# Two convolutions with group norms on one core: who issues the loads of x, and when

### Which function is being tuned?

```python
# layer 0: group norm, then a 3x3 convolution with weights mixed per image by a softmax
pooled = gn(x).mean(axis=(2, 3))
routing = softmax(pooled @ fc_w.T + fc_b)
kernels = einsum('bn,noihw->boihw', routing, w_experts)
x = x + conv3x3(pad(gn(x), reflect), kernels) + bias
# layer 1: group norm, quantization by the greatest value of all, 3x3 convolution of integers
v = gn(x)
scale_input = max(abs(v)) / 128
x_q = round(clip(v / scale_input, -127, 127))
x = x + conv3x3(x_q, weight_int8) * (scale_input * scale_weight) + bias1
```

### What was edited?

ScalarE's queue issues the loads of x of the next image, and the small load of its end rows, both chunks of a pair together, after it has waited for the convolution of the pair's odd chunk and before it evacuates that chunk. The sync queue keeps the 8 stores of each chunk; the first loads of the kernel (image 0 and four chunks of image 1) and the reloads of mid behind the last image stay there too. Before, the sync queue issued in the order: store of the even chunk, load, store of the odd chunk, load.

```diff
@@ sync queue
                 def image(b, odd, left):
                     for d in range(KC // 2):
                         store(b, d, 0)
-
-                        for c in (2 * d, 2 * d + 1):
-                            if c % 2 == 0:
-                                sp.wait_ge(conv_done, 12 * KC * b + 24 * (d + 1))
-                            if left > 1 or (left == 1 and c < KC - LEAD):
-                                if c < KC - LEAD:
-                                    load_x(b + 1, c + LEAD, 1 - odd)
-                                else:
-                                    load_x(b + 2, c - (KC - LEAD), odd)
-                                    if c == KC - 1:
-                                        load_ends(b + 2, odd)
-                            elif left == 0:
+                        if left == 0:
+
+                            sp.wait_ge(conv_done, 12 * KC * b + 24 * (d + 1))
+                            for c in (2 * d, 2 * d + 1):
                                 if c < 2:
                                     sp.wait_ge(mid_out[c], SENT * (KC // 2 + 1))
                                 sp.dma_start(xs[:, c, 0:CW], mid_chunks[c]).then_inc(first_in, 16)
-                            if c % 2 == 0:
-                                store(b, d, 1)
+                        store(b, d, 1)
@@ ScalarE
+                def load_x(b, i, odd):
+                    act.wait_ge(x_in[i % RING], 16 * (b * (KC // RING) + (i // RING + 1)))
+                    act.sem_inc(load_turn, 1)
+                    c = chunk_of(i)
+                    act.dma_start(xs[:, slot_of(c, odd), :], x[b, c]).then_inc(x_in[i % RING], 16)
+
+                def loads(b, d, odd, left):
+
+                    act.wait_ge(conv_done, 12 * KC * b + 24 * (d + 1))
+                    for c in (2 * d, 2 * d + 1):
+                        if c < KC - LEAD:
+                            load_x(b + 1, c + LEAD, 1 - odd)
+                        elif left > 1:
+                            load_x(b + 2, c - (KC - LEAD), odd)
+                            if c == KC - 1:
+                                act.dma_start(ends_x[:, odd, :, :], ends[b + 2]).then_inc(ends_in[odd], 16)
+
...
                     for k in range(KC):
                         if left > 0 and k == KC - 2:
                             exponentials(b + 1)
+                        if k % 2 and left > 0:
+                            loads(b, k // 2, odd, left)
                         evacuate(b, k, odd)
```

More of the change, by code:

```diff
@@ L210, in load_x @@
                     sp.wait_ge(x_in[i % RING], 16 * (b * (KC // RING) + (i // RING + 1)))
-                    sp.sem_inc(load_turn, 1)
                     c = chunk_of(i)
```

### What does the profiler show before the change?

The page is one execution under the profiler, slowest core; times in us unless marked ns, Lnnn a source line. Parts: engine busy times, 40 slices in busy tenths (PEclk is TensorE's granted clock), DMA queues, the critical chain, the costliest instruction groups (busy, mean ns, idle before and its releaser), DMA issues.

```text
span 3410.1 us, 112690 instructions
## 1 busy us (share of the span) xinstructions
PE 2871.4 (84%) x46406; PEld 1081.3 (32%) x46406; DVE 2561.9 (75%) x2775; ACT 1581.6 (46%) x1057; POOL 134.0 (4%) x438
## 2 busy tenths in 40 slices
PE   2898898888898888888899968888888888888887
PEld 1333333333333333333333323332222222223222
DVE  7666676666666676676676439999989888988887
ACT  1554555554554554555555544444333333333332
POOL 1000000000000000000000000000000000000000
PEclk9999999999999999999999989999999999999999
DMA  8988898898898898888888767999999999999998
GB/s 306 297 284 263 276 292 266 276 286 260 286 303 272 277 297 262 273 277 288 272 280 297 241 212 300 421 426 406 392 389 391 378 381 381 389 383 382 380 381 325
DMA packets 276853, 1086.81 MB, mean 319 GB/s; under 512 B 45648, under 2 KB 45648, under 8 KB 178128
## 3 DMA queue, kind: packets, MB, share of 16 engines
q1 hardware_dynamic: 276432, 1080.84, 89.5%
HBM read 543.79 MB, written 536.87 MB: 317 GB/s over the span
## 4 chain that ended last, share of the span: by engine, by line
issue 49%; DMA 18%; PE 16%; DVE 9%; POOL 3%; ACT 3%; SPq 1%; DVEq 0%; POOLq 0%; ACTq 0%
DMA xs<-mid 16%; PE acc L559 5%; PE acc L465 5%; DVE xs L799 4%; PE acc L446 4%; DVE y L784 3%; ACT y L412 2%; PE acc L574 1%; PE acc L564 1%; POOL rstd L310 1%; DMA xs<-in_x 1%; POOL diff L305 1%; DVE bn L602 1%; SPq L273 1%; SPq L237 0%
## 5 line engine op out<-in xcount | busy, mean ns | idle before, releaser
L602 DVE BATCH_NORM_STATS2 bn<-xs 128x6 f32<-128x512 f32 x1024 | 631.3, 681 | 522.5 <-DMA xs<-in_x 521.1
L465 PE MATMUL acc<-xs,w 32*32 32x512 f32 x24480 | 925.5, 600 | 94.1 <-PE acc L465 51.4
L412 ACT ACTIVATE y<-xs,q_bias,q_scale 128x2048 f32 x256 | 536.5, 2096 | 837.8 <-DMA xs<-mid 735.5
L559 PE MATMUL acc<-xs,w 128*128 128x512 bf16 x3072 | 741.7, 392 | 168.5 <-DVE xs L799 159.6
L376 ACT ACTIVATE y<-acc,y_bias 128x2048 f32<-128x2048 f32 x256 | 503.6, 1967 | 738.4 <-PE acc L465 395.8
L446 PE MATMUL acc<-xs,w 64*32 64x512 f32 x12192 | 785.5, 624 | 39.8 <-issue 39.4
L799 DVE SCALAR_TENSOR_TENSOR xs<-acc,out_scale,xs 128x1024 f32 (+1 forms) x512 | 641.5, 1279 | 45.3 <-PE acc L574 42.8
L676 DVE TENSOR_REDUCE maxs<-squared 128x2048 f32 (+1 forms) x256 | 581.9, 2273 | 86.2 <-ACT squared L381 76.2
L465 PEld LDWEIGHTS acc<-xs,w 32*32 32x32 f32 x24480 | 396.7, 103 | 607.1 <-issue 537.4
L381 ACT ACTIVATE squared<-y,minus_mean 128x2048 f32<-128x2048 f32 x256 | 513.0, 2004 | 34.1 <-ACT y L376 7.0
L559 PEld LDWEIGHTS acc<-xs,w 128*128 128x128 bf16 x3072 | 285.7, 100 | 622.3 <-issue 308.7
(11 more groups left out here) (91 smaller groups left out, 435.7 us busy)
## 6 DMA issues: line engine op xcount, KB each, us to landing
xs<-in_x SPq DMA_DIRECT2D x256, 1028.0 KB, 8.1
mid<-y SPq DMA_DIRECT2D x2048, 128.0 KB, 4.3
xs<-mid SPq DMA_DIRECT2D x256, 1024.0 KB, 14.3
out<-xs SPq DMA_DIRECT2D x256, 1024.0 KB, 12.4
ends_x<-in_ends SPq DMA_DIRECT2D x16, 257.0 KB, 8.3
squared<-in_w_int SPq DMA_DIRECT2D x1, 864.0 KB, 4.8
cst<-in_consts SPq DMA_DIRECT2D x1, 440.0 KB, 4.7
we<-in_w_experts SPq DMA_DIRECT2D x1, 288.0 KB, 12.0
```

The source lines that it names most:

```text
L412: nc.scalar.activation(y[:, u % 2, :], xs[:, j * RING + u, 0:CW], ACT.Identity, scale=q_scale[:, bass.ds(b, 1)], bias=q_bias[:, bass.ds(b, ...
L465: made = nc.tensor.matmul(acc[quadrant((2 * i + 1 + q) % G), at:at + W], w32[quadrant(r), odd, (3 + dx) * T:(4 + dx) * T], rows[:, dx:dx + W],
L559: nc.tensor.matmul(acc[:, at(a)], w8[:, (3 * a + dx) * P:(3 * a + dx + 1) * P], far(a)[:, dx:dx + W], start=(dx == 0), stop=(dx == 2))
L602: last = nc.vector.bn_stats(bn[:, odd, i * G + a, :], rows[:, a, 1:W + 1])
```

### How fast was the old version?

| | us |
|---|---|
| median of 3 runs | 3400.11 |
| the profiled execution, its own time | 3411.88 |
| its span | 3410.1 |
| PE busy | 2871.4 (84%) |
| DVE busy | 2561.9 (75%) |
| ACT busy | 1581.6 (46%) |
| queue 1 (all loads and stores), share of 16 engines | 89.5% |

### Faster or slower?

Faster: a run takes 1.2% less time than it did.

The changed kernel takes 3358.29 us (median of 4 runs, 3355.38 to 3366.21) against 3394.74 us for the kernel before in the same comparison: a ratio of 0.9877, 95% interval 0.9841 to 0.9914, or 42 us less (29 to 54 us). The profiled execution took 3359.9 us, its span is 3358.1 us.

A forecast was written before the change was run, and what follows sets the result against it. The prediction took TensorE to set the first layer's pace, held up by the sync queue, with DMA close to full. Its terms: 3400 - 60 - 80 + 40 = 3300 us, range 3200 to 3415.

The forecast's parts named there:

- its surest gain: At the image's end: the last load for the next image's statistics issued earlier, all 60 us of TensorE's wait taken off.
- TensorE sets the pace, the sync queue holds it up: First layer: TensorE busy 1496 of 1700 us; the sync queue, issuing almost without a gap, delays two things TensorE needs.
- the two things named: The last load for the next image's statistics, about 60 us, and ScalarE's waits for stores of y, about 160 us.
- The last load for the statistics comes earlier; 60 us off: Image's end: ScalarE would issue this load some 8 us earlier, more than the mean wait of 4 us; 60 us off.
- Stores without loads between them go out sooner, so ScalarE waits less for landings; 80 us off: First layer: ScalarE waits about 160 us for stores of y to land; half, 80 us, taken off.
- Two issues ahead of each odd evacuation; 40 us on: Odd chunks: two load issues, some 2 us a pair, mostly hidden behind TensorE's even chunk; 40 us put on the path.
- DMA is close to full and leaves at most an eighth: First layer: DMA engines 87% busy, so at most an eighth to win; hence half, 80 us, of the store waits.
- The strongest way to the other side: Odd chunk's store lands later beside two loads; 1 us more in 128 pairs, about 3530 us; slower by over 0.5%: 0.19.

### Why was the prediction right in direction and wrong in size?

The time fell by 42 us where 100 were forecast; it lies inside the range of 3200 to 3415 us. The main cause of the measured outcome has two sides. TensorE went through mid-image faster, 73.6 instead of 77.2 us for eleven chunks, some 50 us over 14 images. At the image's end, where the forecast wanted its surest gain, nothing was won (45.7 us after, 45.4 before), because ScalarE's own queue set the two loads beside the store of the even chunk. That store then landed 7.3 us after its issue instead of 4.4, each even evacuation waited for such a landing, and TensorE waited for the late evacuations: 108.6 us in 14 images, 84.1 of them at the image's end; before the change 1.4 us. With the same two loads on the same queue, issued one instruction later (behind the odd evacuation), the store landed after 3.2 us, TensorE waited 5.7 us for evacuations, the image's end took 41.8 us, and the kernel 3289.7 us.

That the direction was right is in part luck: the gain in mid-image is none that the forecast added up.

- *TensorE sets the pace, the sync queue holds it up.* Right in the main. With nothing changed but the second load of each pair issued ahead of the odd store on the sync queue, the kernel took 3307.9 us, a ratio of 0.9722 (0.9677 to 0.9767). But the two things named account for only part of it: the largest of TensorE's waits before the change, 94.0 us in 1700 with no releaser shown, is in neither. They fell to 35.3 us, in mid-image from 57.6 to 7.6 us over 14 images, and by their times most look like waits for TensorE's own instructions (56 of 66 end 2.1 to 2.6 us after a 16 KB packet of instructions has started). Shorter busy time of TensorE in mid-image gave another 26 us, and 25 us went back in waits for evacuations there.
- *The last load for the statistics comes earlier; 60 us off.* The wait went, the gain did not come. TensorE's wait for the statistics, 56.6 us in 1700, is gone, but at the same small matmuls it now waits 40.7, 16.2 and 16.0 us for late evacuations. With the evacuations on time (both loads behind the odd evacuation) the image's end was 3.5 us shorter than before the change, some 50 us over 14 images, so the size was near for a kernel that keeps ScalarE on time. It is not all this load's: with it alone moved, the kernel gained about 20 us, and TensorE still waited 30.8 us.
- *Stores without loads between them go out sooner, so ScalarE waits less for landings; 80 us off.* This step failed, and it is the one that made the forecast too large: the late evacuations that came instead also ate the gain of the step above. It failed twice. First, the stores are issued sooner (the even store in 4.7 us instead of 5.6), but the wait is for the landing, and ScalarE waited 326.8 us for landings instead of 133.0. The loads were taken to stand in a store's way in the sync queue alone. There the even store is all issued before its pair's loads. From ScalarE's queue the loads came 3.8 us after the start of the even evacuation, while the issue of the store lasted until 7.1 us after it. Second, the 133.0 us were no time of TensorE's: before the change TensorE waited 1.5 us in 1700 for evacuations, so that term had next to nothing to win. The Trainium skill, "DMA: Bandwidth & Descriptors", section "Queues, rings and completion order", says that each engine takes turns between the queues for which it has work; the traces agree in that the even store's landing is late just where the loads are issued beside it (3.8 us after the start of its evacuation: landing after 7.3 us; 8.0 us after: 3.2 us).
- *Two issues ahead of each odd evacuation; 40 us on.* Too high. The issue of a load was taken as 1 us from one row; most take 0.38 us in the trace before, and the two together 0.98 us (median) in the change. With 1.45 us of extra ScalarE work put ahead of each odd evacuation and the loads left on the sync queue, the time rose from 3307.9 to 3322.1 us, 14 us by the medians and 22 by the ratios. A quarter of the bytes with all issues in place gave 3199.6 us, so the issues don't hold the kernel at 3358.
- *DMA is close to full and leaves at most an eighth.* It did not set the size of the gain: the busy share of the DMA engines fell from 0.87 to 0.85 in the change. That their load costs time is shown all the same: with a quarter of the loads' bytes the kernel took 3199.6 us, 90 us less than the fastest kernel that moved them all (3289.7 us).
- *The strongest way to the other side: two loads in a burst share the DMA engines with a store, 1 us more per pair.* The mechanism was named, but for the odd chunk's store, and with nothing won beside it. It was the even chunk's. Against the same loads one instruction later the change loses 69 us in all (3358.3 against 3289.7, each from its own comparison); in the traces it loses about 4 us in each image, all of it at the image's end (45.7 against 41.8 us; mid-image 73.6 against 73.4).

TensorE's clock has a part in the loss at the image's end. In those stretches of 14 images the granted clock was at its lower level, 1.2 GHz, for 109.2 us before, 102.4 us in the change and 47.8 us with the loads behind the odd evacuation. In the change it fell mostly behind a wait of TensorE for ScalarE before a small matmul (1.5 to 3.5 us). What the clock alone cost there was not tried apart. In mid-image it explains little: 20.5 us at the lower level before, 3.4 us in both kernels with the loads on ScalarE's queue.

Why the loads fall beside the even store can be read from ScalarE's program. The loads stand between the even square and the odd evacuation. As long as the even evacuation is on time, the odd convolution ends some 7 us after its start, and the loads wait for that. When the even evacuation is late, the odd convolution has ended by then, and the loads follow at once. They delay the even store, for whose landing the next even evacuation waits, so that one late landing keeps the next one late. TensorE notices little of it in mid-image, as it needs an evacuation only two chunks later: 24.5 of its 108.6 us of waits for evacuations fall there. In the changed kernel's trace the loads come 7.7 and 7.2 us after the start of the even evacuation in the first two pairs of an image, 4.3 us in the third and 2.5 to 3.2 us in the four after that (means over images 1 to 13). In the second pair they already meet the last DMAs of the even store, whose issue ended 8.8 us after that start, and it lands 7.0 us later.

What first tips an image into this state was not tried apart. The odd evacuation is 1.95 us behind its convolution already in the first pair, and that delay or the first loads beside a store may start it. Nor did a run take the two loads apart from the second queue with the phase held: "second queue" and "beside the store" go together in the change.

### What carries over to other kernels?

To move a load to another engine's queue frees issue time, but it gives up the order between that load and the stores that were ahead of it; look at who waits for the landing of those stores. On an engine that works and issues, place the load behind the instruction whose result others wait for, and check in the timeline that it isn't issued beside the very store for which this engine will wait. The cheaper trial comes first: the same load, earlier on the old queue, brought 93 us here, and the second queue at first only 42. And measure the pace of a stretch on the engine that sets it: by ScalarE's evacuations the change had won nothing in mid-image, by TensorE's convolutions 3.6 us in each image. An engine that falls behind unseen costs where another must wait for its latest work.

The Trainium skill, "DMA: Bandwidth & Descriptors", section "Issuing engines are not separate DMA queues", says that DMAs of several engines interleave on the same 16 DMA engines and that a second issuer saves only the time of issuing. The runs agree in that the second queue made TensorE no faster in mid-image than the sync queue alone with both loads ahead of the odd store (73.6 and 73.4 us for eleven chunks against 72.8).

### What was not expected of the hardware?

- How long a store takes to land went with when the loads beside it were issued: 7.3 against 3.2 us for the same store and the same two loads on the same two queues, with the loads' issue 3.8 or 8.0 us after the evacuation that precedes the store.
- ScalarE issues a load while its own activation is still running: with the loads behind the odd evacuation in the program, they were issued at 1062.64, in an evacuation that ran from 1062.29 for 1.97 us. The activation took as long as without a load behind it (1.97 us).
- TensorE seems to wait for its own instructions beside heavy DMA traffic, as far as the times of the packets tell (56 of 66 waits end 2.1 to 2.6 us after the start of one): 94.0 us in 1700 with one load issued behind each store, 35.3 us in the change. With a quarter of the loads' bytes no such wait was left in mid-image.
- The same bytes took less time on the DMA engines: 89.5% of 3410.1 us before (3052 us), 66.5% and 21.9% of 3358.1 us after (2969 us). Why was not tried.
